# Reordering an AdaLN block: low halves on another engine, modulation by channel, later and earlier waits

## What was changed

Seven things are changed. (1) In batches 1 and 2 the low halves of the up/gate weights are made by VectorE, for the tile before, behind the first chunk of the next tile; the split of the normalised tile follows behind the second chunk instead of ahead of the first. (2) Shift and scale are computed with channels on the partitions, 128x128 blocks of the modulation weights against four columns, instead of as rows that are then transposed; only the gates stay as rows. (3) The output projection's weights are loaded to another place and later, and their high half, low half and scale are taken later. (4) The batch statistics of the last batch are summed within the projection before, and its split is interleaved with the projection's evictions; the first modulation of the second norm follows the normalisation on ScalarE. (5) The feed-forward's start waits for the last projection's evictions in steps. (6) In each super-tile the load of the next tiles is issued behind the first weight load. (7) The output is stored as one whole tile and two half tiles, each once it is complete.

```diff
 # VectorE, phase 1
+            def low_w13(n):
+                done = n - TPB
+                halves = stage_h.rearrange("p (m i l w) -> p l i m w", m=4, i=7, l=2)
+                dve.wait_ge(prep_hi, 2 * done + 1)
+                nc.vector.tensor_tensor(halves[:, 1, 0:3], column_blocks(stage_a, slice(0, 3)), halves[:, 0, 0:3],
+                                        ALU.subtract).then_inc(prep_lo, 1)
+                dve.wait_ge(prep_hi, 2 * done + 2)
+                nc.vector.tensor_tensor(halves[:, 1, 3:7], column_blocks(stage_b, slice(0, 4)), halves[:, 0, 3:7],
+                                        ALU.subtract).then_inc(prep_lo, 1)
...
-                    if qkv and wo and t > 0:
+                    if prep == "w2" and t > 0:
                         split_n(n, t)
...
+                            if prep == "w13" and t > 0 and c == 0:
+                                low_w13(n - 1)
+                            if prep == "w13" and t > 0 and c == 1:
+                                split_n(n, t)
...
-                        split_n(n + 1, 0)
                     if wo:
                         for c in range(TC):
...
+                            if last and t == TPB - 1 and c > 0:
+                                split_n(n + 1, 0, (c - 1,))
+                        if last and t == TPB - 1:
+                            split_n(n + 1, 0, (KC - 1,))
+                        if prep == "w13" and t == TPB - 1:
+                            low_w13(n)
 # VectorE, prologue: peaks in another order
-            for i in range(3):
-                weight_peak(col(block_peaks, i), i)
+            weight_peak(col(block_peaks, 0), 0)
             for i in range(2):
                 mod_peak(col(peaks, 1 + i), i)
+            for i in (1, 2):
+                weight_peak(col(block_peaks, i), i)
 # GpSimd
-                    if prep == "w13":
-                        low_w13(n)
...
-                        if half == 1 and more and it == 6:
+                        if half == 1 and more and it == 5:
                             combine_h(st + 1, 0)
 # ScalarE
-                        if c == 1 and prep == "max" and t == 0:
+                        if c == 1 and prep == "max" and t == 1:
                             weight_high(3)
...
-                        copy_mod_rows((GA, SB, CB, GB))
+                        copy_mod_rows((GA, GB))
 # TensorE
             def mod_channels(vectors):
                 for i in vectors:
                     v = (SA, CA, SB, CB)[i]
-                    pe.wait_ge(mod_copied, v + 1)
+                    pe.wait_ge(wmod_in[v // 2], 16)
+                    weight, first = (wmod_first, SA) if v < GA else (wmod_rest, GA)
                     for c in range(KC):
-                        last = nc.tensor.transpose(ps[bank_mod_t(i)][:, NB * c:NB * (c + 1)],
-                                                   mod_rows[0:NB, v * D + P * c:v * D + P * (c + 1)], ident[0:NB, 0:NB])
+                        at = D * (v - first) + P * c
+                        for k in range(KC):
+                            last = nc.tensor.matmul(ps[bank_mod_t(i)][:, NB * c:NB * (c + 1)], weight[:, k, at:at + P],
+                                                    silu_c[:, NB * k:NB * (k + 1)], start=(k == 0), stop=(k == KC - 1))
...
+                            if final and t == TPB - 1 and k == 1:
+                                pe.wait_ge(r_read, KC * NT)
+                                sum_means(b, 4)
+                            if final and t == TPB - 1 and k == 2:
+                                sum_spreads(b, 4)
...
-            pe.wait_ge(wo_read, TC * (NT + TPB))
+            pe.wait_ge(wo_read, TC * (NT + TPB - 1))
...
+                if hb == 0 and it < 2:
+                    pe.wait_ge(wo_read, TC * (NT + TPB) - (TC - 1, 0)[it])
 # the DMA queue, per super-tile
-                if st < NS - 1:
-                    sp.wait_ge(t2_ready, 2 * KC * (st + 1))
-                    for i in range(2):
-                        sp.dma_start(xh[i].rearrange("p a b -> p (a b)"), x1_dram[2 * st + 2 + i]
-                                     ).then_inc(xh_in[i], 16)
...
                         if HALF * hb + m + 3 < NS * HC:
                             load_w13(HALF * hb + m + 3)
+                        if half == 0 and m == 0 and st < NS - 1:
+                            sp.wait_ge(t2_ready, 2 * KC * (st + 1))
+                            for i in range(2):
+                                sp.dma_start(xh[i].rearrange("p a b -> p (a b)"), x1_dram[2 * st + 2 + i]
+                                             ).then_inc(xh_in[i], 16)
...
-                sp.wait_ge(y_done, 16 * (st + 1))
-                for i in range(2):
-                    sp.dma_start(out_tiles[2 * st + i], x1[i]).then_inc(y_out[i], 16)
+                sp.wait_ge(y_done, 16 * (st + 1) - 2)
+                sp.dma_start(out_tiles[2 * st + 1], x1[1]).then_inc(y_out[1], 16)
+                for tp in range(2):
+                    sp.wait_ge(y_done, 16 * (st + 1) - 1 + tp)
+                    sp.dma_start(out_tiles[2 * st][:, 2 * tp:2 * tp + 2], x1[0][:, 2 * tp:2 * tp + 2]
+                                 ).then_inc(y_out[0], 16)
```

More of the change, by code:

```diff
@@ L109, in adaln_block_kernel @@
         xh = [place(49 + 8 * i, [P, TC, D]) for i in range(2)]
-        xp = [xa, place(24, [P, TC, D])]
+        xp = [(xa[:, 0:2], xa[:, 2:4]), (place(79, [P, 2, D]), place(174, [P, 2, D]))]
         h_sum = place(65, [P, 7, T])
@@ L127, in adaln_block_kernel @@
         watt_stage = [xr[0], xr[1], stage_a.rearrange("p (a b) -> p a b", a=KC),
-                      place(126, [P, KC, D])]
+                      xr[1]]
         ident = place(206, [P, P])
@@ L177, in bank_mod_t @@
         def bank_mod_t(i):
-            return 6 + i if i < 2 else i - 2
+            return 6 + i if i < 2 else i - 1
         def bank_wo(c, t, qkv):
@@ L187, in parts, with chunk @@
             return tile.rearrange("p (i l) t -> p l i t", l=2)
+        def chunk(tile, i):
+            return tile[i // 2][:, i % 2, :] if isinstance(tile, tuple) else tile[:, i, :]
         def ln2_source(st, kk, j):
@@ L364, in _ @@
             sp.dma_start(xa, x_tiles[1]).then_inc(xa_in, 16)
-            sp.wait_ge(mod_ready, 2)
-            sp.dma_start(watt_stage[3], w_att_v[3]).then_inc(watt_in[3], 16)
             sp.dma_start(had, hadamard).then_inc(had_in, 16)
@@ L373, in _ @@
                              ).then_inc(wmod_in[i + 1], 16)
+            sp.wait_ge(wsplit, 2)
+            sp.dma_start(watt_stage[3], w_att_v[3]).then_inc(watt_in[3], 16)
             def gates():
@@ L427, in phase1 @@
                         else:
-                            sp.wait_ge(r_ready, KC * (NT - 1))
+                            sp.wait_ge(h1_done, KC * NT)
                         i = t - (TPB - 2)
-                        sp.dma_start(xp[i].rearrange("p a b -> p (a b)"), x1_dram[i]).then_inc(xh_in[i], 16)
+                        for h in range(2):
+                            sp.dma_start(xp[i][h].rearrange("p a b -> p (a b)"), x1_dram[i][:, 2 * D * h:2 * D * (h + 1)]
+                                         ).then_inc(xh_in[i], 16)
                     if prep == "max":
@@ L437, in phase1 @@
                         if t >= 2:
-                            sp.wait_ge(mod_ready, 6)
+                            sp.wait_ge(mod_ready, 2)
+                            if t == TPB - 1:
+                                sp.wait_ge(wsplit, 4)
                             sp.dma_start(xr[t - 2], x_tiles[t - 2]).then_inc(xr_in[t - 2], 16)
@@ L505, in _ @@
                 if st > 0:
-                    sp.wait_ge(y_out[0], 16 * st)
+                    sp.wait_ge(y_out[0], 32 * st)
                     sp.wait_ge(y_out[1], 16 * st)
@@ L533, in _ @@
                         load_w2(r)
-                sp.wait_ge(y_done, 16 * (st + 1))
-                for i in range(2):
-                    sp.dma_start(out_tiles[2 * st + i], x1[i]).then_inc(y_out[i], 16)
-            for i in range(2):
-                sp.wait_ge(y_out[i], 16 * NS)
+                sp.wait_ge(y_done, 16 * (st + 1) - 2)
[4 more added lines that the diff above has]
+                                 ).then_inc(y_out[0], 16)
+            sp.wait_ge(y_out[0], 32 * NS)
+            sp.wait_ge(y_out[1], 16 * NS)
         @block.gpsimd
@@ L614, in combine_w13 @@
                 nc.gpsimd.tensor_tensor(s4, a12, s2, ALU.subtract).then_inc(comb, 1)
[L616 to L625, removed]
             def power2(n):
@@ L798, in copy_mod_rows @@
             def copy_mod_rows(vectors):
-                for v in vectors:
-                    act.wait_ge(mod_ready, v + 1)
+                for i, v in enumerate(vectors):
+                    act.wait_ge(mod_ready, i + 1)
                     copy(mod_rows[0:NB, v * D:(v + 1) * D], ps[bank_mod(v)][0:NB, :]).then_inc(mod_copied, 1)
-            copy_mod_rows((SA, CA))
             def weight_high(i):
```

(93 more changed lines are left out.)

## What the kernel has to compute

```python
mod = (silu(c) @ wmod).reshape(4, 6, 1, 512)          # c: 4 x 512
sa, ca, ga, sb, cb, gb = (mod[:, i] for i in range(6))
ga = (2 * (ga >= 0) - 1) * maximum(abs(ga), 0.25)     # gb likewise
h = layernorm(x) * (1 + ca) + sa                      # x: 4 x 2048 x 512, float32
x = x + ga * attention(h)
h = layernorm(x) * (1 + cb) + sb
x = x + gb * ffn(h)

# attention(h)
r, k, v = sigmoid(h @ Wr.T), h @ Wk.T, h @ Wv.T
d = sigmoid(decay); scale = exp(pos * log(d))
out = r * cumsum(k * v / maximum(scale, 1e-10), over time) * scale
out = (out - mean) * rsqrt(var + eps) * gn_weight + gn_bias   # over time and channels of a batch
return out @ Wo.T

# ffn(h)
hidden = fwht(silu(h @ W1.T) * (h @ W3.T))            # hidden size 2048
return hidden @ W2.T
```

## Where the time went without the edit

| what | value |
| --- | --- |
| median of three runs | 2651.29 us |
| the profiled execution's own time | 2650.61 us |
| its span | 2648.8 us |
| TensorE busy | 2542.9 us (96%) |
| VectorE busy | 1798.3 us (68%) |
| ScalarE busy | 1119.3 us (42%) |
| GpSimd busy | 1012.9 us (38%) |
| chain that ended last | TensorE 69%, GpSimd 4%, DMA 3% |
| last output stores issued at | 2641.33 us |

### Its profile

The page is one execution under the profiler, slowest core; times in us unless marked ns, Lnnn a source line. Parts: engine busy times, 40 slices in busy tenths (PEclk is TensorE's granted clock), DMA queues, the critical chain, the costliest instruction groups (busy, mean ns, idle before and its releaser), DMA issues.

```text
span 2648.8 us, 37384 instructions
## 1 busy us (share of the span) xinstructions
PE 2542.9 (96%) x14480; PEld 1429.9 (54%) x14480; DVE 1798.3 (68%) x2216; ACT 1119.3 (42%) x1618; POOL 1012.9 (38%) x708
## 2 busy tenths in 40 slices
PE   6998998999988999999999999999999999999998
PEld 2344444444433566475665746556475664746656
DVE  7788787787755767566576666757566675766655
ACT  3234435436445535435343443533444353354432
POOL 0114464464446325233423523433343252334223
PEclk8999999999999999999999999999999999999999
DMA  7232334234545423432532343353243235224321
GB/s 269 101 143 88 112 109 166 92 127 151 183 141 231 163 98 110 181 100 105 192 116 88 123 170 102 101 192 110 91 166 125 98 110 189 98 98 162 116 89 62
DMA packets 102549, 348.68 MB, mean 132 GB/s; under 512 B 7140, under 2 KB 22884, under 8 KB 94568
## 3 DMA queue, kind: packets, MB, share of 16 engines
q1 hardware_dynamic: 102376, 346.29, 37.1%
HBM read 286.47 MB, written 59.79 MB: 131 GB/s over the span
## 4 chain that ended last, share of the span: by engine, by line
PE 69%; POOL 4%; DMA 3%; issue 2%; DVE 1%; ACT 1%; POOLq 0%; DVEq 0%; ACTq 0%
PE bank L1728 13%; PE bank L1732 12%; PE bank L1730 12%; PE bank L1804 7%; PE bank L1802 7%; PE bank L1805 7%; DMA arena<-w_scratch 3%; PE bank L1530 2%; PE bank L1528 2%; PE bank L1529 2%; PE bank L1536 1%; POOL arena L688 1%; PE bank L1691 1%; PE bank L1690 1%; PE bank L1689 1%
## 5 line engine op out<-in xcount | busy, mean ns | idle before, releaser
L1728 PE MATMUL bank<-arena 128*128 128x512 f16 x1792 | 680.7, 380 | 23.3 <-DMA arena<-w_scratch 12.3
L1730 PE MATMUL bank<-arena 128*128 128x512 f16 x1792 | 680.6, 380 | 0.0
L1732 PE MATMUL bank<-arena 128*128 128x512 f16 x1792 | 680.4, 380 | 0.0
L751 ACT ACTIVATE arena<-bank 128x512 f32<-128x512 f32 (+1 forms) x502 | 297.4, 597 | 893.8 <-PE bank L1732 719.5
L1802 PE MATMUL bank<-arena 128*128 128x256 f16 x1792 | 488.5, 273 | 0.0
L1805 PE MATMUL bank<-arena 128*128 128x256 f16 x1792 | 488.5, 273 | 0.0
L1804 PE MATMUL bank<-arena 128*128 128x256 f16 x1792 | 488.4, 273 | 0.0
L751 ACT ACTIVATE arena<-arena 128x512 f16<-128x512 f32 (+4 forms) x392 | 356.5, 950 | 151.3 <-POOL arena L722 59.2
L717 POOL TENSOR_TENSOR arena<-arena 128x512 f32<-128x512 f32 x64 | 95.2, 1487 | 653.3 <-DVE arena L1431 454.3
L1528 PE MATMUL bank<-arena 128*128 128x512 f16 x768 | 297.5, 387 | 43.6 <-DVE arena L1322 25.5
L1728 PEld LDWEIGHTS bank<-arena 128*128 128x128 f16 x1792 | 175.6, 98 | 232.5 <-DMA arena<-w_scratch 15.3
(11 more groups left out here) (155 smaller groups left out, 3683.5 us busy)
## 6 DMA issues: line engine op xcount, KB each, us to landing
arena<-w_scratch SPq DMA_DIRECT2D x128, 896.0 KB, 4.6
arena<-w_scratch SPq DMA_DIRECT2D x112, 512.0 KB, 3.3
arena<-x SPq DMA_DIRECT2D x32, 1024.0 KB, 5.4
arena<-x_scratch SPq DMA_DIRECT2D x32, 1024.0 KB, 8.4
x_scratch<-arena SPq DMA_DIRECT2D x16, 1024.0 KB, 3.9
out<-arena SPq DMA_DIRECT2D x16, 1024.0 KB, 5.5
w_scratch<-arena SPq DMA_DIRECT2D x8, 1792.0 KB, 7.0
arena<-w SPq DMA_DIRECT2D x8, 1024.0 KB, 8.1
```

The source lines that it names most:

```text
L751: return nc.scalar.activation(dst, src, ACT.Copy, scale=scale)
L1728: nc.tensor.matmul(psum[:, :], buf[:, kk, 2 * w, :], hop[:, h, 2 * kk, :], start=(first and kk == 0), stop=False, skip_group_check=True)
L1730: nc.tensor.matmul(psum[:, :], buf[:, kk, 2 * w, :], hop[:, h, 2 * kk + 1, :], start=False, stop=False, skip_group_check=True)
L1732: end = nc.tensor.matmul(psum[:, :], buf[:, kk, 2 * w + 1, :], hop[:, h, 2 * kk, :], start=False, stop=(last and kk == 1), skip_group_chec ...
```

## Expected

The prediction took TensorE to bound the kernel, busy for 2542.9 of 2648.8 us, with its idle time and lowered clock as what could go. Its terms summed to 62 us gained, giving 2589 us, between 2573 and 2614.

## Timing with the edit

Faster: a run takes 3.1% less time than it did.

The changed kernel takes 2567.07 us (median of 4 runs, 2566.86 to 2568.87) against 2651.66 us for the kernel before in the same job: ratio 0.9685, 95% interval 0.9668 to 0.9702, or 84.6 us. The profiled execution's span is 2565.1 us.

What follows compares the result with a forecast made beforehand.

Steps and rivals of the forecast that it cites:

- the prediction's account of the wait: Batches 1 and 2: VectorE's first key-value product late, behind low halves slowed to 10.66 us beside GpSimd; 25.5 us of waits.
- I count 30 us of these 37: Batches 1 and 2: removing the 25.5 us wait and recovering some 12 us of clock, counted as 30 us gained.
- The batch statistics ... 9 us: Between attention and feed-forward: statistics move under matmuls, as the projection waits there for VectorE's evictions; 9 us gained.
- Projecting the modulation by channel ... perhaps 3: Modulation projected by channel, together with the relaxed start of the feed-forward: perhaps 3 us gained.
- The output projection's high half, 5.5 us: First tile: the copy of the output projection's high half leaves it; 5.5 us gained.
- The feed-forward's weight load, 12 us: Six super-tiles: the weight load that misses by up to 2.7 us loses its competitor; 12 us gained.
- the last store, 3 us: End of the kernel: last store shrinks from two tiles to half a tile; about 3 us gained.
- The rival that did not come: Up/gate low halves on VectorE take 18 us, second chunk waits in eight tiles: 2696 us; slower by over 0.2%, chance 0.03.

## Afterwards

### Why the prediction's direction was right and its size wrong

**The main cause.** The largest part, 39 of 84 us, comes from batches 1 and 2. There TensorE waited 25.3 us for VectorE's first key-value product of six tiles, and its clock was at half (1.2 GHz) for 27.3 us, partly inside these waits. TensorE starts a tile with five products of 12 matmuls at 0.2155 us before it needs that key-value product, so it may end 12.9 us after the tile's start. In the kernel before it ended at 16.2 us in four of the six tiles (waits of 3.0 to 3.1 us) and at about 19.5 us in the first of each batch (6.5 us), because two things met: the split of the normalised tile stood ahead of it, and it was slowed to 10.66 us by GpSimd's low halves. With either put back alone the kernel took 2569.35 us (split first) and 2568.46 us (low halves on GpSimd), as the changed kernel's 2567.07; with both put back it took 2603.99. So the prediction's account of the wait (late, because the split is ahead and slow) was right, but either half of the remedy would have done. The Trainium skill, "SBUF — State Buffer", section "Who interferes with whom", says that a VectorE instruction with two SBUF inputs contends with a GpSimd instruction that reads SBUF, and that the ports they share are an exclusive lock. The traces agree: beside GpSimd's subtractions the scan took 3.84 us instead of 1.28 and the split ended 0.5 us behind the last of them, while VectorE's product out of PSUM kept its 0.75 us.

**Where the sum of 62 us failed.** The direction and the main mechanism were right; the sum left out one term and had others too small, and one had the wrong sign. Against its terms, batches 1 and 2 gave 8.8 us more than forecast, the stretch behind batch 3 9.6 and the feed-forward 14.5, while the beginning and batch 3, forecast at 8.5, lost 3.2.

- *"I count 30 us of these 37"*, the wait of 25 us and a clock loss of 12 us in batches 1 and 2, discounted without a reason: the stage gave 38.8 us. Of it 25.3 us were the waits, 1.5 two shorter waits, and some 10 us the matmuls that started 0.43 instead of 0.2155 us apart. The rest, about 1.5 us, is time around the waits. Half of the 27.3 us at half clock, 13.6, would be too much, because 5.5 us of them passed while TensorE had nothing to run. So the clock alone was a little less than the 12 us, and the discount was the error.
- *The sums at the start of a super-tile were left out.* The kernel before had 8.7 us there in seven waits for ScalarE, and the diff moves GpSimd's sums one step earlier. With the sums alone put back the kernel took 2578.75 us, 11.7 us more (10.2 in the feed-forward of the profiled execution). This is the largest single omission that a run shows.
- *"The batch statistics ... 9 us"*: with them alone put back the kernel took 2572.24 us, 5.2 more, of which the profiled execution lost 4.4 in this place. The stretch from the last projection of batch 3 to the feed-forward gave 18.6 us: its waits fell from 16.1 to 3.3 us, and the kernel before ran 17.1 us of it at half clock, some 6.5 of them inside waits, the changed one none. The clock was left out here. Which of the other edits (the split between the evictions, the normalisation ahead of the modulation, the stepwise start) gave the other 14 us stays open.
- *"Projecting the modulation by channel ... perhaps 3"* was wrong in sign for the first tile. The 64 matmuls with four columns took 13.79 us, 0.215 each, where the eight products in rows and their transposes had been done by 23.8 us; VectorE waited 6.45 us for them with two weight peaks still to do, and the first attention product started 5.9 us later. With all weight peaks put first it started 4.3 us sooner.
- *The output projection's high half, 5.5 us*: that wait is gone, but the stretch from the first attention product to batch 1's first projection gained 4.0 us. It now has 10.2 us at half clock, where the kernel before had 6.8 around that wait. The later load was not put back by itself.
- *The feed-forward's weight load, 12 us*, and *the last store, 3 us*, fit the traces: the wait of 12.3 us is gone, and from GpSimd's last addition to the end it is now 3.2 us (2561.86 to 2565.07) against 7.5. Neither was put back by itself, but the stretch adds up: 12.3 us, 7.5 us of waits for ScalarE, 2 us around the twelve waits that went, 3.4 us for two half-clock stretches of 3.4 us each, and 4.3 us at the end make the 29.5 us that it gave.

**The clock beside a wait.** In the kernel before, the first such wait with its half-clock stretch looks like this: TensorE is idle in the first row and back at work in the second, both at half clock (busy times of PE, PEld, DVE, ACT and POOL; PEclk, DMA, GB/s):

```profile
254.10:257.40 3.30, 0.01 (x1) 0.02 (x2) 3.23 (x2) 0.00 (x0) 2.02 (x1) 0.50 0.86 320
257.40:260.90 3.50, 3.50 (x9) 1.29 (x10) 3.06 (x4) 0.00 (x0) 0.97 (x1) 0.50 1.02 399
```

The Trainium skill, "TensorE: Matmul & The Clock Gate", section "HAM oscillation — how this bites in real kernels", describes a kernel whose wait recurs in every iteration, with the clock lowered behind each, and counts that loss beside the wait; the trace agrees, with six waits and six stretches at half clock.

**The rival that did not come.** The prediction's way to end slower had the up/gate low halves on VectorE at 18 us a tile, as slow as the split beside GpSimd. They took 4.0 us in the tile that starts at 326 us, since with this work gone GpSimd had nothing to run beside them.

### What to carry to other kernels

A late operand is a budget, not an order: work out how long the consumer can go before it needs it (here five products, 12.9 us), and see which operations together overrun it; here moving either of two was enough. A wait on TensorE is priced with what the clock does behind it, less the half-clock time that lies inside the wait: here six waits of 3.0 to 6.5 us had a half-clock stretch each, some 10 us beside 25.3 of waiting, and the waits of 1.2 to 1.4 us with GpSimd's sums put back had none. A row of short waits, seven of 1.2 us, counts by its total. When work moves to an engine that is behind a long chain, look at what that engine could do meanwhile, as two of VectorE's weight peaks, 4.6 us, fit into its 6.45 us of waiting.

### What the runs showed of the hardware that was not expected

The granted clock fell while TensorE was busy. In the changed kernel the second lot of matmuls with 128x128 float32 weights and only four columns begins at 78.6 us, straight behind float16 products at full clock (2.4 GHz), and the clock is at half (1.2 GHz) from 82.8 us for 10.2 us, with TensorE busy by the profile all the while. The matmuls, and the busy times, clock, DMA share and GB/s of the two stretches:

```profile
78.60 9.82 PE L1580 MATMUL bank<-arena 128*128 128x4 f32 x64
88.35 9.34 PE L1566 MATMUL bank<-arena 128*4 128x512 f32 x16
```

```profile
78.00:82.80 4.80, 4.80 (x43) 4.54 (x41) 4.34 (x14) 0.69 (x1) 0.00 (x0) 1.00 0.54 181
82.80:93.00 10.20, 10.20 (x33) 6.28 (x34) 8.34 (x16) 0.00 (x0) 3.75 (x3) 0.50 0.34 120
```

All six variants of the changed kernel show such a stretch, of 10.2 or 13.7 us, that begins between 76.5 and 82.6 us. Which property of these matmuls lets the clock fall, no run separates.

VectorE's slowdown beside GpSimd looks like a wait for whole instructions rather than a share of speed. The scan that took 3.84 us ended 1.1 us behind a GpSimd subtraction (336.5 to 337.6 us), which is about its own 1.28 us. With both the split and GpSimd's low halves put back, the split's last two subtractions ended 0.5 us behind GpSimd's two, and took 3.58 and 4.55 us where 0.69 is their own time.
